# Attention output normalised by rows through DMA instead of transposes, projections split, x normalised earlier

### What does this kernel compute?

```python
mod = (silu(c) @ wmod).reshape(32, 6, 1, 256)           # sa, ca, ga, sb, cb, gb
ga = sign(ga) * max(abs(ga), 0.25)                      # gb likewise
h = layernorm(x) * (1 + ca) + sa
q, k, v = split(h @ Wqkv)                               # 16 heads of 16
logits = q k^T / 4 + slope[head] * (pos_j - pos_i)      # causal, j <= i
attn = softmax(logits)
x = x + ga * ((attn @ v) @ Wout)
h = layernorm(x) * (1 + cb) + sb
x = x + gb * ffn(h)       # layernorm, ternary w1, gelu, layernorm, ternary w2
```

### Which lines change?

The values' output stays heads by tokens. The ones of the weights now stand between the value columns, so that even rows of `o_sum` hold values and odd rows sums. SyncE's queue moves both to SBUF (`attn`, `sums`), VectorE inverts the sums, and two more transfers, through DRAM, spread each inverse over its head's 16 rows; VectorE multiplies. The transposes of the values and of the normalised rows are gone, and with them ten uses of the shared banks become seven. The projections of k and v and the output projection are placed at other pairs, some cut in two; the maximum's transpose stands after pair 2 instead of pair 0; x is normalised on ScalarE in the last slot of the batch before instead of in the first slot. In the setup the four parts of the ternary weights are made in one block, one slot later for the first two.

```diff
-MISC_BEFORE = (0, 3, 5, 7)
-MT, OT = 0, 1
-XT, WO = (2, 4), (3, 5)
-QK = (2, 3)
-VP, AT = (2, 5), (3, 4)
-MISC_PER_BATCH = 10
+XT, WO = (0, 2), (3, 4)
+MT = (1, 5, 8, 11)
+QK = ((6, 7), (9, 10))
+VP = (12, 13)
+MISC_PER_BATCH = 7
...
+            def take_values(n, g):
+
+                k, rows_ = g // 2, slice(64 * (g % 2), 64 * (g % 2) + 64)
+                sp.wait_ge(osum_ok, GROUPS * n + g + 1)
+                wait(sp, attn_ok, KC * (n - 1) + k + 1)
+                sp.dma_start(sums[k][rows_, :], o_sum[g % 2][1:P:32, :]).then_inc(taken[g], 16)
+                sp.dma_start(attn[k][rows_, 0, :], o_sum[g % 2][0:P:2, :]).then_inc(taken[g], 16)
+
+            def spread_inverses(n, k):
+
+                inverses = io["inverses"][k]
+                sp.wait_ge(recip_ok, KC * n + k + 1)
+                sp.dma_start(inverses, sums[k][:, :]).then_inc(inverse_out[k], 16)
+                sp.wait_ge(inverse_out[k], 16 * (n + 1))
+                sp.dma_start(attn[k][:, 1, :], inverses.unsqueeze(1).to_broadcast([PAIRS, HD, T])).then_inc(inverse_in[k], 16)
...
+                if there(b - 1):
+                    take_values(b - 1, 1)
+                    spread_inverses(b - 1, 0)
                 n = b - 2
                 if there(n):
...
+                if there(b - 1):
+                    take_values(b - 1, 2)
...
+                if there(b + 1):
+                    stack(b, 0, (par + 1) % 2)
+                if there(b - 1):
+                    take_values(b - 1, 3)
+                    spread_inverses(b - 1, 1)
+                if there(b + 1):
+                    stack(b, 1, (par + 1) % 2)
+                if there(b):
+                    take_values(b, 0)
...
-                act.activation(attn_hi[k], misc[AT[k] % 2][:, :], ACT.Copy).then_inc(athi_ok, 1)
+                act.activation(attn_hi[k], attn[k][:, 0, :], ACT.Copy).then_inc(athi_ok, 1)
...
-                        if s == 0 and u < NT and prep:
-                            normalise_x(b + 1, (par + 1) % 2, u)
...
+                        if s == 3 and u >= 6 and there(b + 2):
+                            normalise_x(b + 2, par, u - 6)
...
-                            wait(act, ot_ps, n_pv - 1)
+                            before = b + v - (vg < 2)
+                            if there(before):
+                                act.wait_ge(taken[(vg + 2) % GROUPS], 32 * (before + 1))
...
+            def invert_sums(n, k):
+
+                for g in (2 * k, 2 * k + 1):
+                    dve.wait_ge(taken[g], 32 * (n + 1))
+                dve.reciprocal(sums[k][:, :], sums[k][:, :]).then_inc(recip_ok, 1)
+
+            def normalise_values(n, k):
+
+                dve.wait_ge(inverse_in[k], 16 * (n + 1))
+                dve.tensor_tensor(attn[k][:, 0, :], attn[k][:, 0, :], attn[k][:, 1, :], ALU.mult).then_inc(norm_ok, 1)
...
-                        if u == 1 and there(b + m):
+                        if u == 5 and there(b + m):
...
-                            dve.reciprocal(recip[:, :], ot[:, :, HD]).then_inc(recip_ok, 1)
...
-                            dve.tensor_tensor(
-                                attn[(par + 1) % 2][:, :, 64 * s:64 * s + 64].rearrange("p i (h d) -> p i h d", d=HD),
-                                ot[:, :, 0:HD].rearrange("p (i h) d -> p i h d", h=HG),
-                                recip[:, :].rearrange("p (i h) -> p i h", h=HG).unsqueeze(3).to_broadcast([P, NT, HG, HD]),
-                                ALU.mult).then_inc(misc_ok[OT], 1)
...
+                        if s in (1, 3) and u == 2 and there(b - 1):
+                            invert_sums(b - 1, s // 2)
+                        if s in (0, 2) and u == 3 and there(b - 2 + s // 2):
+                            normalise_values(b - 2 + s // 2, 1 - s // 2)
+                        if s in (0, 2) and u == 6 and there(b - 2 + s // 2):
+                            rest_of_values(b - 2 + s // 2, 1 - s // 2)
...
-                        if (b, s, u) == (-1, 2, 9):
+                        if (b, s, u) == (-1, 3, 9):
                             weight_scales()
-                            ternary_weights(0, 1)
-                        if (b, s, u) == (-1, 3, 9):
-                            ternary_weights(2, 3)
+                            ternary_weights(0, 1, 2, 3)
                             modulation_rows()
...
-            def transpose_values(bank, n, g):
-                pe.wait_ge(osum_ok, GROUPS * n + g + 1)
-                for i in range(NT):
-                    ins = pe.transpose(bank[:, P * i:P * i + P], o_sum[g % 2][:, P * i:P * i + P], ident[:, :])
-                ins.then_inc(ot_ps, 1)
...
-            def transpose_attn(bank, b, q, k):
-                done = (b, 2 * k + 1)
-                pe.wait_ge(misc_ok[OT], misc_uses_before(*done, OT) + 1)
-                for t in range(NT):
-                    ins = pe.transpose(bank[:, P * t:P * t + P], attn[q][:, t, P * k:P * k + P], ident[:, :])
-                ins.then_inc(at_ps, 1)
...
-                        if pair == 0:
+                        if s == 0 and pair == 0 and there(b):
+                            project_v(misc[VP[1] % 2], (3,))
+                        if s == 0 and pair == 0:
+                            if prep:
+                                transpose_x(misc_free(b, XT[0]), b + 1, (par + 1) % 2, 0)
+                            else:
+                                misc_skip(b, XT[0])
+                        if s > 1 and pair == 0 and prep:
+                            project_qk(misc[QK[s - 2][1] % 2], b + 1, s - 2, 1, (1,))
+                        if pair == 2:
                             if there(b + m):
...
+                        if (s, pair) in ((0, 4), (1, 0)):
+                            if there(b - 2):
+                                project_out(misc_free(b, WO[s]), b - 2, s)
...
+                        if s in (1, 2) and pair == 4:
+                            if prep:
+                                project_qk(misc_free(b, QK[s - 1][1]), b + 1, s - 1, 1, (0,))
```

More of the change, by code:

```diff
@@ L57, in wait_apart, with misc_uses_before @@
     eng.sem_inc(passed, 1)
-def misc_uses_before(b, slot, order):
-    return (b + 1) * MISC_PER_BATCH + MISC_BEFORE[slot] + order // 2
+def misc_uses_before(b, order):
+    return (b + 1) * MISC_PER_BATCH + order // 2
 def unit_of(b, s, u):
@@ L124, in attention_phase @@
     o_sum = [sb(f"o_sum{i}", [P, T]) for i in range(2)]
-    recip = sb("recip", [P, 16])
-    attn = [sb(f"attn{i}", [P, NT, C]) for i in range(2)]
+    sums = [sb(f"sums{k}", [P, 32]) for k in range(KC)]
+    attn = [sb(f"attn{k}", [P, 2, T]) for k in range(KC)]
     attn_hi_all, attn_lo_all = sb("attn_hi", [P, KC * T], F32R), sb("attn_lo", [P, KC * T], F32R)
@@ L153, in attention_phase @@
         sem(n) for n in ("stats_ok", "aggr_ok", "var_ok", "rstd_ok", "mmr_ok", "xhat_ok"))
-    xt_ps, qk_ps, v_ps, mx_ps, ex_ps, pv_ps, ot_ps, mt_ps, at_ps, wo_ps = (
-        sem(n) for n in ("xt_ps", "qk_ps", "v_ps", "mx_ps", "ex_ps", "pv_ps", "ot_ps", "mt_ps", "at_ps", "wo_ps"))
+    xt_ps, qk_ps, v_ps, mx_ps, ex_ps, pv_ps, mt_ps, wo_ps = (
+        sem(n) for n in ("xt_ps", "qk_ps", "v_ps", "mx_ps", "ex_ps", "pv_ps", "mt_ps", "wo_ps"))
+    taken = [sem(f"taken{g}") for g in range(GROUPS)]
+    inverse_out, inverse_in = ([sem(f"inverse_{a}{k}") for k in range(KC)] for a in ("out", "in"))
+    norm_ok, attn_ok = sem("norm_ok"), sem("attn_ok")
     hi_ok, exp_ok, osum_ok = sem("hi_ok"), sem("exp_ok"), sem("osum_ok")
@@ L173, in iterations @@
             body(b, b // 2, b % 2)
-    mask_in = attn[0][:, 1:NT, :].rearrange("p t c -> p (t c)")[:, 0:MASK_COLS]
-    c_t, e_t, d_t, silu = (attn[0][:, 0, 64 * i:64 * i + KC * NB].rearrange("p (k b) -> p k b", k=KC) for i in range(4))
+    staged = attn[0][:, :, :].rearrange("p a t -> p (a t)")
+    mask_in = staged[:, C:C + MASK_COLS]
+    c_t, e_t, d_t, silu = (staged[:, 64 * i:64 * i + KC * NB].rearrange("p (k b) -> p k b", k=KC) for i in range(4))
     w_mod = probs[0][:, 0:6, :].rearrange("p u n -> p (u n)").rearrange("p (k n) -> p k n", k=KC)
@@ L237, in _, with stack @@
             sp.dma_start(w_out[:, :, :], io["w_out"].rearrange("(k p) n -> p k n", p=P)).then_inc(w_out_in, 16)
+            def take_values(n, g):
[10 more added lines that the diff above has]
+                sp.dma_start(attn[k][:, 1, :], inverses.unsqueeze(1).to_broadcast([PAIRS, HD, T])).then_inc(inverse_in[k], 16)
+            def stack(b, tile, q):
+                wait(sp, ex_ps, GROUPS * UNITS * b)
+                for order in QK[tile]:
+                    sp.wait_ge(misc_ok[order % 2], misc_uses_before(b, order) + 1)
+                for st, hi, lo, lo_row in ((q_st, "q_hi", "q_lo", 1), (k_st, "k_hi", "k_lo", 2)):
+                    for row in range(3):
+                        src = dense[lo if row == lo_row else hi]
+                        sp.dma_start(st[q][row:P:4, 4 * tile:4 * tile + 4, :].bitcast(F32),
```

(158 more changed lines are left out.)

26 lines of the change are left out of this document (6 added, 20 removed).

### What did one profiled run look like?

How to read it: one execution, slowest core, us unless ns; L and a number is a source line. 1 busy time by engine, 2 the same in 40 slices (tenths; PEclk the granted TensorE clock), 3 DMA queues, 4 the chain that set the end, 5 groups by cost and what they waited for, 6 DMA issues and landing times. The chain is left out here.

```text
span 2398.9 us, 59847 instructions
## 1 busy us (share of the span) xinstructions
PE 2271.4 (95%) x23622; PEld 1652.4 (69%) x23622; DVE 1701.1 (71%) x4089; ACT 1634.5 (68%) x2958; POOL 863.8 (36%) x1013
## 2 busy tenths in 40 slices
PE   4999999999999999999999999994899999999997
PEld 3566666666666666666666666662699999999996
DVE  5677777777777777777777777763777777777764
ACT  3566676667666666667666766661788888888873
POOL 2222232223222322223222322222566666666643
PEclk8799999999999999999999999997899999999999
DMA  6223422333233322332233323213233233333221
GB/s 238 92 78 107 135 85 84 110 123 98 84 107 107 118 84 83 110 130 92 84 110 120 102 84 102 98 52 116 82 94 91 91 94 97 97 91 90 69 60 47
DMA packets 184395, 235.93 MB, mean 98 GB/s; under 512 B 19859, under 2 KB 127891, under 8 KB 183861
## 3 DMA queue, kind: packets, MB, share of 16 engines
q1 hardware_dynamic: 174916, 227.64, 29.0%
q0 software_dynamic: 9200, 4.47, 0.8%
HBM read 92.33 MB, written 35.85 MB: 53 GB/s over the span
## 5 line engine op out<-in xcount | busy, mean ns | idle before, releaser
L431 ACT ACTIVATE probs<-ex_bank 128x512 f32<-128x512 f32 x1280 | 701.2, 595 | 356.1 <-PE ex_bank L695 352.1
L667 PE MATMUL mx_bank<-k_st,q_st 63*128 63x256 f32 (+2 forms) x2048 | 587.8, 375 | 15.9 <-DVE row_max L552 13.8
L682 PE MATMUL ex_bank<-q_st,k_st 64*128 64x256 f32 (+2 forms) x2048 | 577.0, 371 | 16.0 <-ACT probs L431 15.2
L667 PEld LDWEIGHTS mx_bank<-k_st,q_st 63*128 63x128 f32 x2048 | 308.9, 188 | 181.1 <-issue 57.7
L318 POOL DMA_DIRECT2D q_st<-neg_max x256 | 141.1, 554 | 746.7 <-PE ex_bank L695 633.0
L552 DVE TENSOR_REDUCE row_max<-mx_bank 128x1 f32<-128x512 f32 x512 | 331.3, 684 | 83.9 <-PE mx_bank L695 82.2
L788 PE MATMUL pv_bank<-probs,v_ones 128*32 128x512 f32 (+3 forms) x4096 | 328.5, 439 | 0.3 <-ACT probs L431 0.3
L1187 DVE SCALAR_TENSOR_TENSOR f_ulo<-ut_ps,gain,f_uhi 128x512 fp32r<-128x512 f32 x256 | 192.2, 751 | 192.5 <-ACT f_uhi L1056 192.4
L682 PEld LDWEIGHTS ex_bank<-q_st,k_st 64*128 64x128 f32 x2048 | 300.0, 186 | 41.4 <-ACT probs L431 35.1
L555 DVE TENSOR_REDUCE row_max<-mx_bank 128x1 f32<-128x384 f32 x512 | 280.7, 548 | 0.0
L695 PE MATMUL mx_bank<-masks 64*128 64x64 bf16 (+1 forms) x3584 | 279.0, 197 | 0.0
(11 more groups left out here) (156 smaller groups left out, 4950.0 us busy)
## 6 DMA issues: line engine op xcount, KB each, us to landing
q_st<-dense_q_hi SPq DMA_DIRECT2D x128, 256.0 KB, 2.5
k_st<-dense_k_hi SPq DMA_DIRECT2D x128, 256.0 KB, 3.2
x<-in_x SPq DMA_DIRECT2D x32, 512.0 KB, 5.5
q_st<-dense_q_lo SPq DMA_DIRECT2D x64, 256.0 KB, 2.5
k_st<-dense_k_lo SPq DMA_DIRECT2D x64, 256.0 KB, 3.3
res<-in_x SPq DMA_DIRECT2D x32, 512.0 KB, 4.1
x_rows<-res SPq DMA_DIRECT2D x32, 512.0 KB, 4.5
f_x<-x_rows SPq DMA_DIRECT2D x32, 512.0 KB, 3.7
```

Of the source, the lines that this page charges most:

```text
L431: act.activation(probs[g % 2][:, u, :], ex_bank[u % 2][:, :], ACT.Exp).then_inc(exp_ok, 1)
L667: pe.matmul(bank[:, at:at + keys], q_st[q][rows, pair, P * block_:P * block_ + P], k_st[q][rows, pair, 0:keys], start=(half == 0), stop=False)
L682: pe.matmul(bank[:, at:at + T - first], k_st[q][rows, pair, P * keys:P * keys + P], q_st[q][rows, pair, first:T], start=(half == 0), stop= ...
```

### How long did it take before?

| | |
|---|---|
| Median of 3 runs | 2400.23 us (2395.91 to 2402.4) |
| Profiled execution, its own time | 2400.67 us |
| Span in the profile | 2398.9 us |
| Busy, share of the span: PE / DVE / ACT / POOL | 95% / 71% / 68% / 36% |
| DMA | 235.93 MB, mean 98 GB/s |
| Mean granted clock of TensorE | 0.981 |

### Did it help?

Slower: a run takes 7.3% more time than it did.

The changed kernel takes 2574.62 us (median of 4 runs, 2568.15 to 2576.44) against 2399.36 us: ratio 1.0726, 95% interval 1.0702 to 1.075. It is 175 us slower. The profiled execution's span is 2566.3 us.

A forecast was written before the change was run, and what follows sets the result against it. The prediction took TensorE to bound the attention part, busy 470.0 of 480 us. From 2400 us it took 132 us for the transposes and added 13 us given back, about 2281 us, between 2235 and 2340 us.

The forecast's parts named there:

- the new spread of the projections: Projection matmuls on TensorE, all kept but spread more evenly: gain set at zero against a VectorE nearer its limit.
- The price of a transpose: TensorE, each batch: 0.59 us per group of four transposes, 192 groups in 32 batches, 113 us saved on the path.
- The other 19 us of the prediction's 132: TensorE's idle time in front of the removed transposes, counted as saved on the path: 19 us.
- The transfers for the inverses: New transfers in each batch: claimed to have most of a slot to land; no time was charged.
- The strongest way to the other side: VectorE's maxima behind late inverses, two of 2.7 us per batch: 173 us cost, about 2454 us; slower given 0.09.
- VectorE's balance: VectorE, off the path: loses 54.4 and 30.2 us of row operations, gains multiply and reciprocal per half, about the same.
- The end: Last batch: its round trip through DRAM is exposed, costing about 6 us.
- The start's 7 us: Setup: two more ternary parts in one block, six operations of 1.23 us, stop VectorE's maxima, about 7 us.

### Why was the prediction wrong?

The prediction said 2281 us, faster; it measured 2574.62 us, slower by 7.3%. Three steps stand behind that.

**The main cause: the new places of small work in queues that run in order.** A batch runs in four slots of five pairs of score blocks each. The change moved the transpose of the row maxima later by two pairs of its slot and the normalisation of x into the last slot, where GpSimd does both the maxima's transfer and the last four small operations of x's statistics. GpSimd started the transfer first, ScalarE stood 2.26 us behind the statistics, and TensorE 2.88 us behind ScalarE, and much the same in nearly every batch. With the maxima alone put back at their early place in that slot the kernel took 2460.1 us, 114.5 us less. The change also put roundings and copies of ScalarE, which had stood behind the pairs, between the two exponentials of a pair, where they hold back the next pair's scores. With these, and the normalisation of x, moved behind the pairs as well it took 2371.6 us, another 88.5 us less and 26 us below the kernel before in the same comparison (2397.6 us). The two together are 203 us, more than the whole loss of 175 us. The split holds for this order of undoing: moving the normalisation alone two units later gave 2465.7 us, because it lifts the same pause. The prediction had set the new spread of the projections at zero, and the new places of the maxima and of ScalarE's work it did not price at all.

The Trainium skill, "Perfetto Trace Analysis" (section "Tensor Engine Instruction (MATMUL, LD_WEIGHTS)"), says that the queues of ScalarE, VectorE and GpSimd are strictly first in, first out. The trace agrees: with the statistics ready at 688.0 us, GpSimd began on them at 690.53 us, behind the transfer at 689.38 us.

**The clock, which the prediction left out.** TensorE's granted clock was 1.00 in the batches of the kernel before (480 to 960 us). After the pause of 2.88 us that ended at 694.18 us it was 0.57 and 0.58 in the next two stretches of 2 us, that is mostly at 1.2 GHz. With the pause filled by twelve useless matmuls in each batch, and ScalarE's wait left as it was, the kernel took 2516.5 us: 58 us of the loss came through the clock that fell after this pause. These 58 us are no third share beside the two above: putting the maxima back removes the pause and what follows it together.

The Trainium skill, "TensorE: Matmul & The Clock Gate" (section "HAM oscillation — how this bites in real kernels"), describes a kernel in which a wait for DMA, repeated in its loop, lowers the clock in every round, and counts half of the time at the low clock as lost. The trace agrees with the first, here with a pause of 2.88 us behind ScalarE. For the second, the mean clock of 0.944 is, with two levels, 2 x 0.056 x 2566 = 287 us at 1.2 GHz, and 0.978 with the pause filled is 2 x 0.022 x 2514 = 111 us. By the page that difference is worth 88 us, as an estimate; 58 us were measured, and the measurement decides.

**The price of a transpose.** The prediction read 0.59 us from the first of four transposes to the next score matmul, made 113 us of it, and put all of that on the path. Leaving out three of every four of these transposes in the kernel before saved 21 us (2376.2 us against 2397.5 us), not 85 us. At one place, in the second slot of a batch, the second score matmul of the next pair started 1.22 us after the maxima's transpose with four transposes in between, and 1.21 us with one. There are two banks for the exponentials' scores, and ScalarE's two exponentials of 0.6 us set when both are free; the transposes lay in that gap. TensorE's share of 98% busy did not show it: the ends of its overlapping matmuls are modelled, and with three of four transposes left out it was still busy 467.2 of 480 us. The other 19 us of the prediction's 132, idle time ahead of the transposes, were not tried alone; with the maxima put back, ScalarE's work behind the pairs and all 24 transposes gone, the kernel is 26 us ahead of the one before, where the forecast was 119 us.

**What was right, and the small terms.** The transfers for the inverses kept VectorE waiting in none of the batches: it waited for them twice, 8.8 us in all, behind the last batch. The strongest way to the other side that the prediction named, maxima stuck behind late inverses (with an assumed 2.7 us each), did not happen. VectorE's balance held too: 54.4 and 30.2 us of row operations went, and 43.6 and 21.9 us came. The end cost more than the 6 us set for it without a row: TensorE waits 11.5 us for the last rest before the last projection. The start's 7 us did not show as a longer wait of TensorE for VectorE's maxima: 9.9 us instead of 13.8 us. They were also counted too high, as six operations of 1.23 us: a ternary part is two operations of some 0.75 us and one of 1.23 us, 5.5 us for the two parts.

Not tried: whether the added transfers slow the others in a way that matters. The maxima's transfers between 480 and 1440 us landed after 2.8 us (median) instead of 2.0 us, but with the maxima put back and ScalarE's work behind the pairs, and the same transfers, after 2.1 us.

### What carries over to other kernels?

Before pricing work that is taken off the busiest engine, take away part of it in the old kernel, or look at what releases the next instruction: here the time from one pair's scores to the next was set by two exponentials and two banks, and leaving three of four transposes out gave a quarter of their issue time (21 us of 85). When work is moved, look at each engine's list around the new place, for what stands ahead of it and what it holds up; small work of an engine that serves two buffers went better behind the pair than between. A pause of the matmul engine is priced at its length plus what follows at the low clock.

### What was not expected of the hardware?

A pause of TensorE of 2.88 us, once in some 54 us of otherwise dense matmuls, was followed by a clock granted mostly at half: 0.57 and 0.58 in the next two stretches of 2 us. With only the maxima put back it still fell in places, to 0.50 from 666 to 668 us, behind waits of 0.40 and 0.62 us. Twelve matmuls of no use in 3.07 us, in each batch, made the kernel 58 us faster. A transfer of 4 KB (the row maxima) landed after 2.0 us in the median before, 2.8 us after the change and 3.1 us with the statistics put ahead of it, all between 480 and 1440 us, though the transfer itself is the same; what slowed it is not shown.
